# Pairwise field interactions: a fifth of the tiles with the batch on partitions, summed by ScalarE

**Trace summary.** The page is one execution under the profiler, slowest core; times in us unless marked ns, Lnnn a source line. Parts: engine busy times, 40 slices in busy tenths (PEclk is TensorE's granted clock), DMA queues, the critical chain, the costliest instruction groups (busy, mean ns, idle before and its releaser), DMA issues.

```text
span 433.1 us, 11854 instructions
## 1 busy us (share of the span) xinstructions
PE 414.0 (96%) x5140; PEld 297.0 (69%) x5140; DVE 304.9 (70%) x319; ACT 82.7 (19%) x199; POOL 243.0 (56%) x260
## 2 busy tenths in 40 slices
PE   5579999989999999899999999999999999999997
PEld 3348999656777766677777667777776799965442
DVE  0127777777878898879889998889999888850000
ACT  1232305130030032112000603030005011201222
POOL 5777777777777777777777777777770000000000
PEclk9889999999999999999999999999999999999999
DMA  6897111111112333434334433344342100000000
GB/s 193 302 316 267 28 30 31 26 24 30 28 25 41 77 76 77 81 74 86 75 76 82 88 74 77 78 81 93 79 77 56 35 5 4 3 2 2 0 0 1
DMA packets 64246, 30.35 MB, mean 70 GB/s; under 512 B 50913, under 2 KB 57905, under 8 KB 64194
## 3 DMA queue, kind: packets, MB, share of 16 engines
q1 hardware_dynamic: 55458, 20.14, 18.4%
q0 software_dynamic: 8192, 8.40, 9.9%
q10 hardware_dynamic: 544, 1.05, 0.7%
HBM read 24.32 MB, written 5.25 MB: 68 GB/s over the span
## 4 chain that ended last, share of the span: by engine, by line
PE 90%; DMA 2%; POOL 2%; issue 2%; DVE 2%; ACT 1%; SPq 1%; ACTq 0%; DVEq 0%
PE t_ps L430 51%; PE acc L448 26%; PE t_ps L475 10%; POOL gathered L382 2%; PE tp L401 2%; DMA gathered<-tbl_dram,idx 1%; PE tp L406 1%; DVE prod L535 1%; SPq L335 1%; DMA idx<-ids_dram 1%; ACT xt L570 1%; DMA xt<-squares_dram 1%; PE t_ps L504 0%; DVE b_fold L544 0%; ACT w_eff L570 0%
## 5 line engine op out<-in xcount | busy, mean ns | idle before, releaser
L535 DVE TENSOR_TENSOR prod<-t_ps,xt 128x1024 f32<-128x1024 f32 (+1 forms) x248 | 272.1, 1144 | 73.9 <-PE t_ps L430 69.5
L382 POOL DMA_INDIRECT gathered<-tbl_dram,idx x256 | 242.8, 948 | 81.0 <-issue 76.5
L430 PE MATMUL t_ps<-xt,kres 64*128 64x256 f32 (+1 forms) x2480 | 237.3, 342 | 6.1 <-ACT xt L570 3.8
L430 PEld LDWEIGHTS t_ps<-xt,kres 64*128 64x128 f32 x2480 | 197.7, 188 | 45.4 <-issue 23.8
L448 PE MATMUL acc<-prod,sel 128*32 128x256 f32 (+1 forms) x2480 | 120.7, 339 | 0.0
L448 PEld LDWEIGHTS acc<-prod,sel 128*32 128x32 f32 x2480 | 69.6, 110 | 42.0 <-issue 8.7
L570 ACT ACTIVATE mixed<-xt 64x256 f32<-64x256 f32 (+2 forms) x140 | 55.4, 395 | 33.0 <-DMA xt<-squares_dram 26.0
L570 ACT ACTIVATE pij<-acc 128x256 f32<-128x256 f32 (+1 forms) x20 | 6.8, 341 | 200.9 <-PE acc L448 200.9
L475 PE MATMUL t_ps<-pij,w_eff 128*128 128x512 f32 x64 | 28.0, 595 | 0.0
L535 DVE TENSOR_TENSOR prod<-t_ps,mixed 128x1024 f32<-128x1024 f32 (+1 forms) x20 | 20.1, 1003 | 7.5 <-PE t_ps L430 4.0
L475 PEld LDWEIGHTS t_ps<-pij,w_eff 128*128 128x128 f32 x64 | 12.0, 190 | 14.7 <-issue 14.5
(11 more groups left out here) (13 smaller groups left out, 12.7 us busy)
## 6 DMA issues: line engine op xcount, KB each, us to landing
kres<-kres_dram SPq DMA_DIRECT2D x9, 768.0 KB, 6.2
gathered<-tbl_dram,idx POOLq DMA_INDIRECT x256
squares_dram<-turned SPq DMA_DIRECT2D x128, 32.0 KB
xt<-squares_dram SPq DMA_DIRECT2D x32, 128.0 KB
squares_dram<-turned SPq DMA_DIRECT2D x64, 16.0 KB
xt<-squares_dram SPq DMA_DIRECT2D x16, 64.0 KB
pij<-w_pair_dram ACTq DMA_DIRECT2D x1, 512.0 KB, 4.1
pij<-w_dram ACTq DMA_DIRECT2D x1, 512.0 KB, 5.2
```

Source lines behind the costliest of these rows:

```text
L382: pool.indirect_dma_start(out=gathered[b % GSLOTS][:, t, DIM * half:DIM * (half + 1)], out_offset=None, in_=tables[f], in_offset=bass.Indi ...
L430: mm = pe.matmul(t_ps[:, i % TBUFS, h, s * rows:(s + 1) * rows], kres[64 * h:64 * h + 64, (first + s) * P:(first + s + 1) * P], xt[64 * h: ...
L535: last = nc.vector.tensor_tensor(to[:, :, s:s + at, :], t[:, :, s:s + at, :], factors(i, s, at), ALU.mult)
```

**Starting point.**

- time, median of 3 runs: 434.86 us (434.4 to 435.02)
- profiled execution, its own time: 434.91 us
- profiled execution, its span: 433.1 us
- TensorE matmuls busy: 414.0 us (96%)
- VectorE busy: 304.9 us (70%)
- ScalarE busy: 82.7 us (19%)
- GpSimd busy: 243.0 us (56%)
- chain that ended last: TensorE 90% of the span

**Reference program.**

```python
# e: (1024, 32, 64), one gathered row of each of 32 tables
rows, cols = np.triu_indices(32, k=1)            # 496 pairs of fields
p, q = e[:, rows, :], e[:, cols, :]
pij = jnp.einsum('bpe,dpe,bpd->bp', p, kernel, q)  # (1024, 496)
z = pij @ W.T + b                                # (1024, 256)
h = jnp.concatenate([z, dense_ctx], axis=1)
h = jnp.maximum(h @ W_top1 + b_top1, 0.0)
h = jnp.maximum(h @ W_top2 + b_top2, 0.0)
y = h @ W_top3
```

**Patch.** Steps that pair the first two blocks (fields 0 to 3) with blocks 4 to 15 become kind "B": 24 of the 124 steps of each pass, 6 tiles of each 128-row pass and 12 of each 256-row pass, 48 of 248. They are taken out of the order of the other steps and put back four steps at a time, at six places of the pass. For them x is the stationary operand and K the moving one, so that batch rows lie on partitions. VectorE multiplies by the gathered blocks as they are (`xb`), into one of two buffers. ScalarE sums the 64 columns of each pair with a copy that has an accumulator output (16 a tile, 768 in all); the sums are a column each of `b_sums`. At the end of the last quarter of a pass TensorE adds `b_sums` to `acc` with matmuls by the identity. GpSimd's blocks 0 and 1 get buffers of their own (two sets), the others seven slots instead of eight.

```diff
+B_FIRST = 4
+B_PLACES = (4, 8, 12, 15, 18, 21)
+B_FIELDS = 4
 def steps_of_a_pass():
...
     for n in range(1, BLOCKS):
         for m in range(n - n % 2):
-            steps.append(("R", m, n, (2 * n, (2 * m, 2 * m + 1)), (2 * n + 1, (2 * m, 2 * m + 1))))
+            other = n >= B_FIRST and 2 * m < B_FIELDS
+            (b_steps if other else steps).append(
+                ("B" if other else "R", m, n, (2 * n, (2 * m, 2 * m + 1)), (2 * n + 1, (2 * m, 2 * m + 1))))
...
+    for u in range(len(steps) // 4 + 1):
+        for b, place in enumerate(B_PLACES):
+            if place == u:
+                out += b_steps[4 * b:4 * b + 4]
+                quads += [len(steps) // 2 + 2 * b, len(steps) // 2 + 2 * b + 1]
+        out += steps[4 * u:4 * u + 4]
+        quads += [2 * u, 2 * u + 1][:len(steps[4 * u:4 * u + 4]) // 2]
+    return out, quads
...
+BPRODS = 2
...
-GSLOTS = 8
+GSLOTS = 7
+B_BLOCKS = B_FIELDS // 2
...
+B_RATE = 4
+B_PARTS_AT, parts = {}, []
+for i in range(NM):
+    B_PARTS_AT[i], parts = parts[:B_RATE], parts[B_RATE:]
+    parts += [(i, part) for part in range(16 if is_b(i) else 0)]
...
+        xb = sb("xb", [P, 2, 2, B_BLOCKS, P])
+        bprod = sb("bprod", [P, BPRODS, 2, 512])
+        b_sums = sb("b_sums", [P, 2, 2, P])
...
             def products(i):
...
-                for s in range(k):
+                for j in range(2 if is_b(i) else 0):
+
+                    s, at = (first, P * j) if k == 2 else (first + 2 * j, 0)
+                    for h in range(2):
+                        mm = pe.matmul(t_ps[:, i % TBUFS, h, 256 * j:256 * (j + 1)],
+                                       xt[64 * h:64 * h + 64, STEPS[s][2], XT_AT[p] + at:XT_AT[p] + at + P],
+                                       kres[64 * h:64 * h + 64, s * P:(s + 2) * P], start=True, stop=True)
+                for s in range(0 if is_b(i) else k):
...
             def sum_over_e(g):
...
+                if g in QUARTER_END and q == QUARTERS - 1:
+                    pe.wait_ge(b_summed, b_macros_until(p))
+                    tiles = rows // P
+                    for t in range(tiles):
+                        for col in range(4):
+                            mm = pe.matmul(acc[32 * col:32 * col + 32, 0:rows], b_sums[:, p % 2, t, 32 * col:32 * col + 32],
+                                           wide[:, P * (1 - t):P * (1 - t) + rows], start=False, stop=(t == tiles - 1))
...
             def multiply(i):
...
+                if is_b(i):
+                    if i == min(b for b in B_MACROS if MACROS[b][0] == p):
+                        for b in range(p * BLOCKS, p * BLOCKS + B_BLOCKS):
+                            dve.wait_ge(block_in[SLOT[b]], landed(b))
+                    dve.wait_ge(t_ready, i + 1)
+                    n = B_NUMBER[i]
+                    if n >= BPRODS:
+                        dve.wait_ge(b_summed, n - BPRODS + 1)
+                    to, t = (x.rearrange("p h (j c) -> p (h j) c", j=k // 2)
+                             for x in (bprod[:, n % BPRODS, :, :], t_ps[:, i % TBUFS, :, :]))
+                    nc.vector.tensor_tensor(to, t, factors(i, 0, k), ALU.mult).then_inc(prod_ready, 1)
+                    return
...
+            def sum_b(i, part):
+
+                p, first, k = MACROS[i]
+                n = B_NUMBER[i]
+                h, j, m, half = part // 8, part // 4 % 2, part // 2 % 2, part % 2
+                s, t = (first + m, j) if k == 2 else (first + 2 * j + m, 0)
+                row = pij_row(s, h, half) % P
+                if n == 0 and part == 0:
+                    act.wait_ge(b_sums_clear, 3)
+                if part == 0:
+                    act.wait_ge(prod_ready, i + 1)
+                x = bprod[:, n % BPRODS, h, 256 * j + 128 * m + 64 * half:256 * j + 128 * m + 64 * half + 64]
+                last = nc.scalar.activation(x, x, ACT.Copy, accum_out=b_sums[:, p % 2, t, row:row + 1])
+                if part == 15:
+                    last.then_inc(b_summed, 1)
...
+                for b, part in B_PARTS_AT.get(i, ()):
+                    sum_b(b, part)
```

More of the change, by code:

```diff
@@ L25 @@
 HALVES = BATCH // HALF
+B_FIRST = 4
+B_PLACES = (4, 8, 12, 15, 18, 21)
+B_FIELDS = 4
 def steps_of_a_pass():
-    steps = []
+    steps, b_steps = [], []
     def extra(kind, w):
@@ L54, in steps_of_a_pass @@
             steps += [extra("Y", n // 4 - 1), extra("Z", n // 4 - 1)]
-    return steps + [extra("Y", 3), extra("Z", 3)]
-STEPS = steps_of_a_pass()
+    steps += [extra("Y", 3), extra("Z", 3)]
+    assert len(b_steps) == 4 * len(B_PLACES)
+    out, quads = [], []
+    for u in range(len(steps) // 4 + 1):
[6 more added lines that the diff above has]
+    return out, quads
+STEPS, QUADS = steps_of_a_pass()
 NSTEPS = len(STEPS)
-assert NSTEPS == FIELDS * (FIELDS - 1) // 8
+assert NSTEPS == FIELDS * (FIELDS - 1) // 8 and sorted(QUADS) == list(range(NSTEPS // 2))
 MACROS = [(p, s, HALF // PASS_ROWS[p]) for p in range(NPASS) for s in range(0, NSTEPS, HALF // PASS_ROWS[p])]
@@ L70, with is_b, b_macros_until @@
 QUARTERS = 4
-Q_STEPS = 32
+Q_QUADS = 16
 GROUP = 4
 LAG = TBUFS
+def is_b(i):
+    return STEPS[MACROS[i][1]][0] == "B"
+B_MACROS = [i for i in range(NM) if is_b(i)]
+B_NUMBER = {i: b for b, i in enumerate(B_MACROS)}
+SUM_MACROS = [i for i in range(NM) if not is_b(i)]
+SUM_NUMBER = {i: n for n, i in enumerate(SUM_MACROS)}
+BPRODS = 2
 def quarter_of(i):
     p, s, _ = MACROS[i]
-    return p, s // Q_STEPS
+    return p, QUADS[s // 2] // Q_QUADS
+def b_macros_until(p):
+    return sum(1 for i in B_MACROS if MACROS[i][0] <= p)
 def groups():
     out = []
-    for _, members in itertools.groupby(range(NM), quarter_of):
+    for _, members in itertools.groupby(SUM_MACROS, quarter_of):
         members = list(members)
@@ L98, with slot_of @@
 SUMS_BEHIND = {members[-1] + LAG: g for g, members in enumerate(GROUPS) if members[-1] + LAG < NM}
-assert len(SUMS_BEHIND) == len(GROUPS) - 1
+assert all(quarter_of(b) == (MACROS[b][0], QUARTERS - 1) for b in B_MACROS)
+SUMS_LEFT = [g for g, members in enumerate(GROUPS) if members[-1] + LAG >= NM]
+assert all(g in QUARTER_END for g in SUMS_LEFT) and len(SUMS_LEFT) <= 2
 assert max(map(len, GROUPS)) + LAG <= PRODS
 def pij_row(s, h, half):
-    quad = s // 2
+    quad = QUADS[s // 2]
     return P * (quad // 16) + 32 * (2 * (s % 2) + h) + 2 * (quad % 16) + half
 FREE_ROW, FREE_ROWS = 28, DENSE // 4
-assert pij_row(NSTEPS - 1, 0, 1) % 32 == FREE_ROW - 1
+assert max(pij_row(s, 0, 1) for s in range(NSTEPS)) == P * (QUARTERS - 1) + 64 + FREE_ROW - 1
 NB = NPASS * BLOCKS
-GSLOTS = 8
+GSLOTS = 7
+B_BLOCKS = B_FIELDS // 2
+def slot_of(b):
+    p, n = b // BLOCKS, b % BLOCKS
+    if n < B_BLOCKS:
+        return GSLOTS + B_BLOCKS * (p % 2) + n
+    return (p * (BLOCKS - B_BLOCKS) + n - B_BLOCKS) % GSLOTS
+SLOT = [slot_of(b) for b in range(NB)]
+BEFORE_IN_SLOT = [max((a for a in range(b) if SLOT[a] == SLOT[b]), default=None) for b in range(NB)]
 def tiles_in(b):
@@ L121, in landed @@
 def landed(b):
-    return sum(32 * tiles_in(i) for i in range(b % GSLOTS, b + 1, GSLOTS))
+    return sum(32 * tiles_in(i) for i in range(b + 1) if SLOT[i] == SLOT[b])
 def needs(i):
@@ L214 @@
     MIX_AT.setdefault(at, []).append(n)
+B_RATE = 4
[3 more added lines that the diff above has]
+    parts += [(i, part) for part in range(16 if is_b(i) else 0)]
+assert not parts
 K_CHUNKS = [(0, 4), (4, 8)] + [(s, min(s + 12, NSTEPS)) for s in range(8, NSTEPS, 12)]
@@ L253, in build @@
         b_fold = sb("b_fold", [P, H1 // P])
-        ident = sb("ident", [P, P])
+        wide = sb("wide", [P, 3 * P])
+        ident = wide[:, P:2 * P]
         sel = sb("sel", [P, 62])
@@ L270, in build, with block_tile @@
         banks = [t_ps[:, (NM + i // 2) % TBUFS, i % 2, :] for i in range(2 * TBUFS)]
+        def block_tile(b):
+            if b % BLOCKS < B_BLOCKS:
+                return xb[:, b // BLOCKS % 2, :, b % BLOCKS, :]
+            return gathered[SLOT[b]][:]
         idx_in = sem("idx_in")
@@ L279, in build @@
         k_in = [sem(f"k_in{c}") for c in range(len(K_CHUNKS))]
-        block_in = [sem(f"block_in{i}") for i in range(GSLOTS)]
+        block_in = [sem(f"block_in{i}") for i in range(GSLOTS + 2 * B_BLOCKS)]
+        b_sums_clear = sem("b_sums_clear")
+        b_summed = sem("b_summed")
         turned_ready = sem("turned_ready")
@@ L310, in _ @@
             sp.dma_start(idx[:, 0, :], ids_at[:, 0, :]).then_inc(idx_in, 16)
-            sp.dma_start(ident[:], ident_in).then_inc(ident_loaded, 16)
+            sp.dma_start(ident, ident_in).then_inc(ident_loaded, 16)
             load_k(0)
@@ L317, in _ @@
                 if c in K_HELD:
-                    sp.wait_ge(block_in[K_HELD[c]], landed(K_HELD[c]))
+                    sp.wait_ge(block_in[SLOT[K_HELD[c]]], landed(K_HELD[c]))
                 load_k(c)
@@ L374, in _ @@
                     pool.wait_ge(idx_rest_in, 16)
[L375 to L378, removed]
+                a = BEFORE_IN_SLOT[b]
+                if a is not None:
```

(64 more changed lines are left out.)

**Predicted.** TensorE was taken to bound the kernel through the middle; 25 us saved there, less gather waits, left about 15 us, and 10 us off for ScalarE and VectorE gave 430 us, range 417 to 452 (faster 0.52, slower 0.42).

**Outcome.** Run time went up by 8.9%.

The changed kernel takes 473.26 us (median of 4 runs, 472.31 to 474.79) against 434.69 us before (4 runs): ratio 1.089, 95% interval 1.0857 to 1.0923. The profiled execution took 472.68 us, its span is 470.9 us. The forecast was 430 us.

A forecast was written before the change was run, and what follows sets the result against it.

The forecast's parts named there:

- 25 us of savings on TensorE: Upper bound on the path: 17 us from 256-row passes plus 11 us from 128-row passes, less about 3 us for identity matmuls.
- some 9 us wait there: In pass 1, starting 6 us earlier, a gathered pair wanted two tiles earlier would be waited for some 9 us.
- 10 us for ScalarE's sums and VectorE: Taken off because VectorE waits for ScalarE's summing copies, some 3 us a pass, and is itself near full.
- The gather limit: GpSimd issues a gather every 1.25 us without a wait, so an earlier pass 1 would wait some 9 us.
- the slower case of 450 us: Summing copies of 0.36 us stretch five stretches per 256-row pass from 11.8 to 13.8 us, 30 us over three passes.
- The saving on TensorE: Moved tiles drop their summing matmuls: 36 in 256-row passes, 1.41 to 0.93 us each, save 17 us; 12 others 11 us.
- the 3 us for the identity matmuls: Time given back on TensorE by the identity matmuls, about 3 us in all.
- The term of the 128-row passes: 12 moved tiles in the 128-row passes go from 1.92 us to about 1 us each, saving 11 us.

**Why the prediction was wrong.**

The forecast was 430 us, 1% faster, with a range of 417 to 452; the kernel took 473.26 us, 8.9% slower. The main cause is one that the forecast did not have: in passes 2 and 3 (counted from 0) VectorE's turns of the gathered blocks come too few tiles ahead of use. There a block is turned by VectorE in 32x32 squares, sent out to `squares_dram` by SyncE and fetched back into `xt`. SyncE fetches block n only behind the transfers out of block n + 1, which wait for the turn of block n + 1; in the wait that was read, 5.8 us went by from that turn to TensorE's use of block n. The change makes the first uses earlier and the turns later, so that the turn of n + 1 stands 1 to 4 tiles ahead of the first use of blocks 7 to 11 instead of 5 to 9, and TensorE may already be up to three tiles ahead of VectorE, which is all the room that there is. It shows in three numbers: with the turns placed up to 10 tiles ahead instead of 6, and all else equal, the changed kernel took 428.61 us; the kernel before (435.14 us beside it), with nothing altered but its turns put as late, took 492.5 us; and the changed kernel without 14 of every 16 sums on ScalarE still took 470.04 us.

Point by point:

- **What the wait costs.** TensorE waited 31.2 us for the fetches in the changed kernel. Besides, its granted clock averages 0.92 over the 106.8 us of pass 2 and 0.94 over the 105.4 us of pass 3, where it had been 1.00: 106.8 x 0.08 + 105.4 x 0.06 = 14.9 us of clock missing. Together 46 us, and early turns gave back 44.9 us in these two passes. TensorE's busy time says the same without the clock: 90.88 and 89.64 us with late turns, 82.83 and 83.55 us with early ones for the same work, 14.1 of the 44.9 us. So about a third of the loss is not the waiting but the slower matmuls behind it. The Trainium skill, in "TensorE: Matmul & The Clock Gate", section "HAM oscillation — how this bites in real kernels", describes waits for DMA between short stretches of matmuls, after which the engine starts again at the lower clock each time. This case's trace agrees in part. Behind a wait of 4.13 us, 32 instructions of the sums took 3.60 us instead of 1.93, the clock's level of 1.2 GHz for 2.4, with a granted clock of 0.57 from 204 to 212 us. But the clock did not fall each time: behind a wait of 3.00 us that ended at 220.55 us, 48 instructions took 5.86 us with a granted clock of 1.00, while behind one of 2.54 us that ended at 303.49 us, 32 instructions of the products took 5.41 us instead of 3.72.

- **The step that failed: which limits were carried over from the profile of before.** The forecast added up 25 us of savings on TensorE, less some 10 us for waits for gathers ("some 9 us wait there") and 10 us for ScalarE's sums and VectorE. It had no term for the path of the turned blocks through `squares_dram` into `xt`, that is, it put it at nothing without a reason. The runs showed 31.2 us of waits there and 14 us of slower matmuls behind them. The forecast took the waits of the old trace as the list of what could bind: TensorE had waited 1.3 us in all for fetches, so that path looked free; its slack was 5 tiles, and the order of steps and the placing function spent it.

- **The gather limit did not come about.** The forecast had pass 1 start 6 us earlier and then wait 9 us for a gathered pair. Pass 0 did not get shorter (59.0 us for 56.9), pass 1 started at 78.4 us instead of 76.2, and the pair was transposed at 96.86 us (97.27 before) without a wait. What an earlier start of pass 1 would have cost no run shows.

- **ScalarE was overestimated, and its delay fell elsewhere.** The forecast put a summing copy at 0.3 us, with 70 to 80 ns allowed for writing the sum, and feared 0.36, at which it had the slower case of 450 us. It costs 0.24 us (268.4 - 82.7 us over 768 copies), and VectorE waited 1.5 us for ScalarE in all. The engine that was held up was TensorE: in passes 0 and 1 ScalarE also copies the blocks that TensorE has turned, and TensorE waited 7.5 us for these copies instead of 3.8, once for 2.54 us just ahead of pass 1; with 14 of every 16 sums left out it was 5.4 us. Of the 10 us that the forecast took off for ScalarE and VectorE, the sums account for about 3 us by that run, 470.04 us for 473.26; it had the late turns too, and what the sums cost with early turns was not tried.

- **The saving on TensorE was half right.** In a 256-row pass it was put at 5.8 us (12 tiles of 0.48), less a share of the 3 us for the identity matmuls; these took 1.05 us in pass 2. With early turns pass 1 lasts 90.3 us for 93.1, pass 2 83.3 for 87.3 and pass 3 84.0 for 85.7, so 2.8, 4.0 and 1.7 us. The term of the 128-row passes was mis-sized: the forecast had 1.92 us a tile, from a stretch at 372 to 395 us that also holds 8.3 us of matmuls of the first layer. Pass 4 before has 31 tiles in 44.0 us, 1.42 us each; it fell by 1.3 us in the changed kernel and by 1.5 us with early turns, not by 5 or 6, and pass 0 grew by 2.1 and 3.1 us. The bound of 25 us in all became a measured 6.5 us (435.14 to 428.61) once the turns were out of the way.

- **The forecast's 430 us lies beside the 428.61 us of the kernel with early turns**, but not for its reasons: its saving was too large, and so were the losses that it set against it.

**What to carry to other kernels.**

When a change alters the order in which inputs are first used, list for each input what has to be issued before it can arrive, here a turn of the next block, and count the distance to first use in tiles before and after; a wait of 1 us in the old profile may have a slack of only a few tiles behind it. A placing function with an estimate of time inside has to be looked at again with every change of the tiles' cost. Count short waits of TensorE for more than their length when the clock falls behind them: here 31 us of waits came with 14 us of slower matmuls.

**What the runs showed of the hardware that was not expected.**

- A ScalarE copy with an accumulator output shows as two rows, an ACTIVATE of 128x64 with a mean of 242 ns and an ACTIVATION_READ_ACCUMULATOR of 188 ns, 430 ns by the sum. They overlap: in the timeline of the changed kernel one pair follows the other every 0.24 us.

```profile
263.51 0.24 ACT L740 ACTIVATE bprod<-bprod 128x64 f32<-128x64 f32 x1
263.65 0.19 ACT L740 ACTIVATION_READ_ACCUMULATOR bprod<-bprod 128x1 f32 x1
...
263.75 0.24 ACT L740 ACTIVATE bprod<-bprod 128x64 f32<-128x64 f32 x1
```

  The rows' means must not be added. The Trainium skill, in "ScalarE: Activation LUTs", section "What ACT_TABLE_LOAD costs", has back-to-back ACTIVATEs overlap by about 93 ns. It says so of two ACTIVATEs and not of an accumulator read; here the read starts 0.14 us after its ACTIVATE, 0.10 us before that one's end, and the next ACTIVATE starts 0.09 us before the read's end, overlaps of about the same size.

- Moving K and holding x costs TensorE the same as the other way round: 384 instructions with 256 columns of K had a mean of 401 ns, 1200 with 256 columns of x 403 ns (384 and 388 ns in the kernel with early turns). VectorE's multiply by the gathered block took 1213 ns, by `xt` 1212 ns.
